# A Mamba and mixture-of-experts layer on one core: experts on sorted tokens, h turned to token-major, inputs made ahead

## The chip, the cores and the metric

The kernel runs on one NeuronCore of one Trainium2 chip. The metric is the device time of one launch in microseconds. Before the change three runs took 2157.15, 2161.23 and 2161.36 us, so the median is 2161.23 us.

## The reference

x is (4, 1024, 256): 4096 tokens of 256 features. After a layer norm without weights the output is x + mamba(xn) + moe(xn).

```python
# mamba, 512 inner channels, 16 states
x_in, z = split(xn @ in_proj_w.T)                      # 512 and 512
x_in = silu(causal_conv4(x_in) + conv_b)
delta_in, B, C = split(x_in @ x_proj_w.T)              # 512, 16, 16
delta = softplus(delta_in @ dt_proj_w.T + dt_proj_b)
h = exp(delta * A) * h + delta * B * x_in              # scan over the 1024 tokens of a sequence
y = sum_over_states(h * C) + D * x_in
mamba = (y * silu(z)) @ out_proj_w.T
# moe, 32 experts of 128 hidden features, 8 chosen per token
w = sigmoid(xn @ Wr + br), the 8 largest kept and divided by their sum
moe = shared_expert(xn) + sum_e w_e * (silu(xn @ Wg_e + bg_e) * (xn @ Wu_e + bu_e)) @ Wd_e + bd_e
```

All tensors are float32.

## The kernel before

Tokens are worked on in 8 chunks of 512, two to a sequence. A chunk is 16 steps, and step s does two things at once: state s of the scan for all 512 channels (four blocks of 128 channels on the partitions, 512 tokens along the free axis), and two experts for all 512 tokens of the chunk. An expert is thus applied to every token and its result is weighted with zero where the token did not choose it. The order in which each engine works is written out by hand; engines meet through semaphores that count.

In a step VectorE forms delta\*x\*B as a product of `du2` in SBUF with the row of B that TensorE has spread over the partitions into the PSUM bank `p_bc` (L1137, two halves of 128x1024). It runs four scans over 512 tokens (L1118), multiplies h with C from `p_bc` (L1160), and for each of two experts adds the bias to the up product and multiplies (L1124), then multiplies with the token weights that were spread into `p_w` (L1131). ScalarE makes the decay exp(delta\*A) for one block at a time into the single bank `p_decay` (L758), and the expert's tanh and copies. GpSimd adds h\*C to y (L561), makes silu (L567) and the low halves of the split hidden values (L573). TensorE runs gate, up and down in three float32r passes per product (L1193, L1345), because each float32 operand is split into a high and a low part.

What the scan of the next chunk needs (layer norm, router, in-projection, convolution, softplus of delta), and what the chunk before still lacks (out-projection, residual), is spread over the 16 steps by the table `FILLS` and by a table per engine. The first chunk's inputs are made by themselves before the first step. Convolution (L945), `softplus_back` (L1047), `softplus_sum` (L1063) and `delta_x` (L1072) are VectorE's part of it. Weights are loaded again in every step from DRAM, where the first chunk has put their split parts (L340, L341 copy the raw weights there first). All DMAs are issued by SP.

```python
def scan(g):
    dve.wait_ge(s_decay, ONE + G * n + g + 1)
    dve.tensor_tensor_scan(h[:, g, :], p_decay[:, :], u_in[:, g, :], h_last[:, s, g:g + 1], ALU.mult, ALU.add)
dve.tensor_tensor(hc[:, :, :], h[:, :, :], all_blocks(p_bc), ALU.mult)
```

Of the kernel before, what the change touches and what calls it, by code (L numbers as in the profile page):

```python
# [6 lines left out]
F32R = mybir.dt.float32r  # L7
ALU = mybir.AluOpType
# [7 lines left out]
HALVES = SEQ // T  # L16
CHUNKS = BATCH * HALVES
# [5 lines left out]
PAD = TAPS - 1  # L23
NE = 32
EN = NE // NS
TOPK = 8
NI = 128
PARTS = 2
ROWS = 8
LN_EPS, SUM_EPS = 1e-5, 1e-9  # L30
BELOW_ALL = -3.3e38


def build_program(nc, io):
    with ExitStack() as ctx:
# [3 lines left out]
        def bank(name):  # L39
            return ctx.enter_context(nc.psum_tensor(name, [P, T], F32))  # L40

        def sem(name):
            return ctx.enter_context(nc.semaphore(name))


        in_w = sb("in_w", [P, PARTS, KM, 2 * DI], F32R)
        dt_fused = sb("dt_fused", [P, G, DI])
        bc_wT = sb("bc_wT", [P, G, 2 * NS])
        out_wT = sb("out_wT", [P, G, DM])
        shared_gu = sb("shared_gu", [P, PARTS, 4 * NI], F32R)  # L50
        shared_dn = sb("shared_dn", [P, 2 * NI])
        router_w = sb("router_w", [P, KM, NE])
        router_b = sb("router_b", [1, NE])
        ones_row = sb("ones_row", [1, P])
        down_b = sb("down_b", [2 * NE, DM])
        shared_down_b = sb("shared_down_b", [P, KM])
        conv_w = sb("conv_w", [P, G, TAPS])
        conv_b = sb("conv_b", [P, G])
        dt_b = sb("dt_b", [P, G])
        a_neg = sb("a_neg", [P, NS * G])  # L60
        half_d = sb("half_d", [P, G])
        gate_b = sb("gate_b", [P, NE + 1])
        half_gate_b = sb("half_gate_b", [P, NE + 1])
        up_b = sb("up_b", [P, NE + 1])
        ident = sb("ident", [P, P])
        pick = sb("pick", [ROWS, ROWS // 2, P], F32R)
        minus_half = sb("minus_half", [P, TT])
        no_past = sb("no_past", [P, G, PAD])


        x_ln = sb("x_ln", [P, TT, DM])
        x_res = sb("x_res", [P, TT, DM])
        stats = sb("stats", [P, TT, 6])
        mean_var = sb("mean_var", [P, TT, 2])
        var_eps = sb("var_eps", [P, TT])
        rstd = sb("rstd", [P, TT])
        xnT = [sb(f"xnT{i}", [P, PARTS, KM, T], F32R) for i in range(2)]
        logits = sb("logits", [P, TT, NE])
        top = sb("top", [P, TT, TOPK])
        without_top = sb("without_top", [P, TT, NE])  # L80
        chosen = sb("chosen", [P, TT, NE])
        aff_e = sb("aff_e", [P, TT, NE])
        aff = sb("aff", [P, TT, NE])
        aff_top = sb("aff_top", [P, TT, NE])
        aff_sum = sb("aff_sum", [P, TT])
# [143 lines left out]

        FILLS = {
# [1222 lines left out]
```

## Time and profile before

| | us | share of the span |
|---|---|---|
| median of three runs | 2161.23 | |
| span of the profiled execution | 2155.8 | |
| TensorE matmul busy | 1892.4 | 88% |
| TensorE weight load busy | 1236.8 | 57% |
| VectorE busy | 1925.6 | 89% |
| ScalarE busy | 1225.5 | 57% |
| GpSimd busy | 1484.3 | 69% |

The profile is of one execution. Its own time is given by its span alone, 2155.8 us from the first to the last instruction; the median of the runs is 5.4 us longer. Busy is the time in which an engine ran at least one instruction, waits and DMA issues left out. Matmuls are pipelined, so that the duration of one is longer than the distance to the next. DMA queues moved 250 MB. The mean granted clock of TensorE was 0.934 of full speed.

### The profile page before, as it was taken

The page shows a single profiled execution, that of the slowest core. Times are in us where ns is not written, and L with a number is a line of the kernel's source. Part 1 is how long each engine was busy: PE and PEld are TensorE (multiplying, and loading weights), DVE is VectorE, ACT ScalarE, POOL GpSimd, SP SyncE. Part 2 cuts the span into 40 slices and gives each one's busy share as a digit, 9 for nine tenths or more (in the row PEclk, how much of TensorE's full clock was granted, in tenths as well). Part 3 has the DMA queues.
Part 4 walks back from the last instruction along what each step waited for, and adds up shares of the span by engine and source line. Part 5 has one row for each costly group of instructions (what it writes and reads, how often), then busy time and mean ns, then how long its engine had stood idle before and what let it go on. Part 6 is the DMA issues. An engine that isn't in the chain of part 4 may idle for free.

```text
span 2155.8 us, 25252 instructions
## 1 busy us (share of the span) xinstructions
PE 1892.4 (88%) x6625; PEld 1236.8 (57%) x6625; DVE 1925.6 (89%) x2003; ACT 1225.5 (57%) x2138; POOL 1484.3 (69%) x911
## 2 busy tenths in 40 slices
PE   6688897989979899798988989899897989979987
PEld 3356554666546655565655665556555666646654
DVE  3599999999899998899989999899989999899995
ACT  2566566555655556456555555556566555655663
POOL 0498798666766668666686667766677666876774
PEclk9898999989989899899998999999998989989998
DMA  9333333223223222223232223223222223223331
GB/s 292 120 153 140 141 157 140 101 107 121 97 98 125 99 103 110 100 99 117 104 121 100 99 99 122 93 101 125 102 107 103 99 99 129 91 101 119 128 124 54
DMA packets 65768, 250.03 MB, mean 116 GB/s; under 512 B 8666, under 2 KB 21946, under 8 KB 48842
## 3 DMA queue, kind: packets, MB, share of 16 engines
q1 hardware_dynamic: 65610, 248.25, 31.5%
q8 instruction: 60, 0.98, 0.2%
q14 instruction: 98, 0.80, 0.1%
HBM read 216.76 MB, written 44.04 MB: 121 GB/s over the span
## 4 chain that ended last, share of the span: by engine, by line
PE 35%; DVE 30%; issue 17%; POOL 8%; ACT 6%; DVEq 1%; POOLq 0%; ACTq 0%
DVE h L1118 9%; PE p_up L1193 8%; PE p_out L1345 7%; PE p_gate L1193 7%; DVE h L1137 6%; DVE act_tile L1124 4%; DVE hc L1160 4%; PE p_side L1193 4%; POOL act_tile L567 3%; PE p_side L1284 3%; DVE scratch L945 3%; ACT p_decay L758 2%; POOL y L561 2%; PE p_side L1225 2%; POOL hid_lo L573 2%
## 5 line engine op out<-in xcount | busy, mean ns | idle before, releaser
L1118 DVE TENSOR_TENSOR_SCAN h<-p_decay,h_last,h 128x512 f32<-128x512 f32 x512 | 655.1, 1280 | 55.2 <-ACT p_decay L758 38.9
L561 POOL TENSOR_TENSOR y<-y,hc 128x1024 f32<-128x1024 f32 x256 | 616.4, 2408 | 112.1 <-DVE hc L1160 78.0
L758 ACT ACTIVATE p_decay<-delta,a_neg 128x512 f32<-128x512 f32 x512 | 352.0, 687 | 431.5 <-DVE h L1118 426.5
L567 POOL TENSOR_TENSOR act_tile<-act_tile,gate_in 128x512 f32<-128x512 f32 x256 | 338.7, 1323 | 351.5 <-ACT act_tile L773 351.5
L1193 PE MATMUL p_up<-xnT,w_gu 128*128 128x512 f32 x1536 | 467.8, 444 | 61.1 <-DVE act_tile L1124 60.7
L1193 PE MATMUL p_gate<-xnT,w_gu 128*128 128x512 f32 x1536 | 431.3, 418 | 12.1 <-ACT gate_in L768 11.2
L1193 PEld LDWEIGHTS p_up<-xnT,w_gu 128*128 128x128 f32 x1536 | 300.2, 207 | 193.5 <-DVE act_tile L1124 109.8
L573 POOL TENSOR_TENSOR hid_lo<-act_tile,hid_hi 128x512 fp32r<-128x512 f32 x256 | 353.0, 1379 | 77.1 <-ACT hid_hi L781 77.0
L1345 PE MATMUL p_out<-hid_hi,w_dn 128*128 128x512 f32 x1024 | 381.1, 414 | 0.2 <-POOL hid_lo L573 0.2
L1193 PEld LDWEIGHTS p_gate<-xnT,w_gu 128*128 128x128 f32 x1536 | 289.4, 196 | 119.1 <-issue 31.3
L1137 DVE TENSOR_TENSOR h<-du,p_bc 128x1024 f32<-128x1024 f32 x256 | 307.6, 1202 | 9.3 <-issue 5.7
L1160 DVE TENSOR_TENSOR hc<-h,p_bc 128x2048 f32<-128x2048 f32 x128 | 292.2, 2283 | 8.3
L1345 PEld LDWEIGHTS p_out<-hid_hi,w_dn 128*128 128x128 f32 x1024 | 207.2, 202 | 57.5 <-issue 6.6
L766 ACT ACTIVATE act_tile<-p_gate,half_gate_b 128x512 f32<-128x512 f32 x256 | 173.2, 676 | 99.2 <-PE p_gate L1193 50.7
L1345 PE MATMUL p_out<-hid_lo,w_dn 128*128 128x512 f32 x512 | 210.3, 411 | 0.0
L1124 DVE SCALAR_TENSOR_TENSOR act_tile<-p_up,up_b,act_tile 128x512 f32<-128x512 f32 x256 | 188.0, 734 | 6.3 <-POOL act_tile L567 6.3
L781 ACT ACTIVATE hid_hi<-act_tile 128x512 fp32r<-128x512 f32 x256 | 159.2, 622 | 58.0 <-DVE act_tile L1131 56.7
L1131 DVE SCALAR_TENSOR_TENSOR act_tile<-act_tile,p_w 128x512 f32<-128x512 f32 x256 | 172.7, 675 | 17.5 <-PE p_w L1337 3.9
L768 ACT ACTIVATE gate_in<-p_gate,gate_b 128x512 f32<-128x512 f32 x256 | 173.7, 678 | 0.0
L773 ACT ACTIVATE act_tile<-act_tile 128x512 f32<-128x512 f32 x256 | 159.2, 622 | 0.0
L1337 PE MATMUL p_w<-rows,pick 8*128 8x512 f32 x256 | 128.5, 502 | 16.4 <-DVE act_tile L1131 15.9
L945 DVE SCALAR_TENSOR_TENSOR scratch<-x_pad,conv_w,scratch 128x512 f32<-128x512 f32 x96 | 112.6, 1173 | 33.8 <-ACT scratch L651 16.6
(128 smaller groups left out, 1854.8 us busy)
## 6 DMA issues: line engine op xcount, KB each, us to landing
w_gu<-gu_store SPq DMA_DIRECT2D x112, 1024.0 KB, 5.4
w_dn<-dn_store SPq DMA_DIRECT2D x112, 512.0 KB, 3.3
gu_store<-w_gu SPq DMA_DIRECT2D x16, 1024.0 KB, 3.9
gu_store<-in_w_gu SPq DMA_DIRECT2D x4, 2048.0 KB, 21.7
w_gu<-gu_store SPq DMA_DIRECT2D x16, 512.0 KB, 4.0
dn_store<-w_dn SPq DMA_DIRECT2D x16, 512.0 KB, 4.7
x_ln<-in_x SPq DMA_DIRECT2D x9, 512.0 KB, 4.7
dn_store<-in_w_dn SPq DMA_DIRECT2D x4, 1024.0 KB, 24.7
```

Source lines behind the costliest of these rows:

```text
L561: pool.tensor_tensor(y[:, blocks, :], y[:, blocks, :], hc[:, blocks, :], ALU.add)\
L567: pool.tensor_tensor(act_tile[j][:, :], act_tile[j][:, :], gate_in[j][:, :], ALU.mult)\
L573: pool.tensor_tensor(hid_lo[j][:, :], act_tile[j][:, :], hid_hi[j][:, :].bitcast(F32), ALU.subtract).then_inc(s_hid_lo, 1)
L758: act.activation(p_decay[:, :], delta[ch.half][:, g, :], ACT.Exp, scale=a_neg[:, s * G + g:s * G + g + 1]).then_inc(s_decay, 1)
L768: act.activation(gate_in[j][:, :], p_gate[:, :], ACT.Identity, bias=gate_b[:, s * EN + j:s * EN + j + 1]).then_inc(s_gate_in, 1)
L945: dve.scalar_tensor_tensor(out=conv[g % 2], in0=tile[:, tap:tap + T], scalar=conv_w[:, g, tap:tap + 1], in1=conv[g % 2], op0=ALU.mult, op1 ...
L1118: dve.tensor_tensor_scan(h[:, g, :], p_decay[:, :], u_in[:, g, :], h_last[:, s, g:g + 1], ALU.mult, ALU.add).then_inc(s_scan, 1)
L1124: dve.scalar_tensor_tensor(out=act_tile[j][:, :], in0=p_up[:, :], scalar=up_b[:, s * EN + j:s * EN + j + 1], in1=act_tile[j][:, :], op0=AL ...
L1137: dve.tensor_tensor(u_in[:, blocks, :], du2[:, blocks, :], all_blocks(p_bc, 2), ALU.mult)\
L1160: dve.tensor_tensor(hc[:, :, :], h[:, :, :], all_blocks(p_bc), ALU.mult).then_inc(s_hc, 1)
L1193: mm = pe.matmul(out[:, :], w, x, start=(start and at == 0), stop=(stop and at == len(passes) - 1))
L1345: mm = pe.matmul(p_out[m][:, :], w_dn[k][:, part, j, m * P:(m + 1) * P], hid[:, :], start=False, stop=(last and part == 1))
```

## The change

The kernel is written anew; the reference that it computes is the same. It has three parts.

Setup for all 4096 tokens. Layer norm, transposes and router run for all 32 tiles of 128 tokens. Counts of the chosen experts are summed with a matmul against a triangle of ones and a scan, so that each choice (token, expert) gets a slot; each expert's slots begin at a multiple of 256, and there are 160 tiles of 256 slots. SP fills the slot buffer `xs_d` in DRAM with padding rows. GpSimd then writes each token's row (256 features, 32 weights, the token's number; 1156 bytes) to its 8 slots, with 256 indirect DMAs of 128 rows. The bias of the routed experts, weighted per token, is stored to `acc_d`.

Mamba inputs for all 8 chunks. In-projection, convolution, softplus, delta\*x and the rows of B are made chunk by chunk and, from the third in `ORDER` on, parked in DRAM. D\*x is turned to token-major and stored as the first term of y.

128 steps. VectorE forms delta\*x\*B from SBUF alone (a DMA has spread B's row over the partitions), scans, and adds to y: TensorE turns h in 16 transposes to token-major, and VectorE adds h\*C with C as a scalar per token. The decay has two PSUM banks, h and the product two SBUF tiles each. The experts run between the scans in gaps, 5 per step: a pair of slot tiles takes 7 gaps, from the loads of rows and of the expert's weights (the expert's number is read into a register of SP) to the scatter that adds the weighted results to `acc_d`, issued by GpSimd. Matmuls are plain float32. z, the shared expert and the out-projection of the chunk before stand in fixed steps (`CHUNK_FILLS`). The last chunk's steps add up the parts and store the output.

```diff
-        FILLS = {
-            (1, "A"): ("post", "out_proj0"), (2, "A"): ("post", "out_proj1"), (2, "B"): ("pre", "xnT0"),
...
+SLOT = 256
+NSLOT = TOKENS * TOPK // SLOT + NE
+PAIRS = NSLOT // 2
+RW = DM + NE + 1
...
+GAPS = 5
+PHASES = 7
...
+            sp.wait_ge(S["pad_row"], 3)
+            some = 20
+            for i in range(0, NSLOT, some):
+                rows = xs_d[i * SLOT:(i + some) * SLOT, :].rearrange("(i h p) r -> h p i r", h=2, p=P)
+                for half in range(2):
+                    sp.dma_start(rows[half], pad_row[:, half:half + 1, :].broadcast_to([P, some, RW]))\
+                      .then_inc(S["pad_fill"], 16)
...
+            for c in range(CHUNKS):
+                sp.wait_ge(S["routed_sb"], 2 * (c + 1))
+                rows = acc_d[0][c * T:(c + 1) * T, :].rearrange("(t p) d -> p t d", p=P)
+                sp.dma_start(rows, routed_b[c % 2]).then_inc(S[f"routed_st{c % 2}"], 16)
...
+            def load_pair(j):
...
+                    expert = expert_of(tile)
+                    by_slot = rows.rearrange("(h p) r -> p h r", p=P)
+                    sp.dma_start(xr[k][:, i, :, :], by_slot[:, :, 0:DM]).then_inc(s_xr[k], 16)
+                    sp.dma_start(gu[k][:, i, :, :], one(io["w_gu"], expert)).then_inc(s_gu[k], 16)
...
+            sp.wait_ge(S["dispatched"], 16 * TILES * TOPK)
...
+            pool.wait_ge(S["pad_fill"], 32 * (NSLOT // 20))
...
+            for t in range(TILES):
+                for k in range(TOPK):
+                    pool.indirect_dma_start(
+                        out=xs_d[:, :], out_offset=bass.IndirectOffsetOnAxis(ap=slot_of[:, t, k:k + 1], axis=0),
+                        in_=xrow[:, t, :], in_offset=None).then_inc(S["dispatched"], 16)
...
+                for half in range(2):
+                    pool.indirect_dma_start(
+                        out=acc_d[i][:, :],
+                        out_offset=bass.IndirectOffsetOnAxis(ap=slot_id[:, j % 4, i, half:half + 1], axis=0),
+                        in_=ys[i][:, half, :], in_offset=None, compute_op=ALU.add).then_inc(S[f"add{i}"], 16)
...
+            act.wait_ge(S["scaled"], SCALED)
+            act.wait_ge(S["routed_st0"], 16 * CHUNKS // 2)
+            act.wait_ge(S["routed_st1"], 16 * CHUNKS // 2)
...
+            def decay(n, g):
...
+                k = G * n + g
+                if k >= 2:
+                    act.wait_ge(S["scan"], k - 1)
...
+                act.activation(bank(k % 2), delta[c % 2][:, g, :], ACT.Exp, scale=a_neg[:, s * G + g:s * G + g + 1])\
...
+            def make_u(n, part):
...
+                dve.tensor_tensor(u[n % 2][:, two, :], du[c % 2][:, two, :],
+                                  brow[:, n % BROWS, :].rearrange("p (o t) -> p o t", o=1).broadcast_to([P, 2, T]),
+                                  ALU.mult).then_inc(S["u"], 1)
...
+            def add_y(n, tt):
...
+                dve.scalar_tensor_tensor(out=out, in0=bank(2 + tt % 2), scalar=bc_all[:, TT * c + tt, NS + s:NS + s + 1],
+                                         in1=out, op0=ALU.mult, op1=ALU.add).then_inc(S["y"], 1)
...
+            for n in range(STEPS):
+                for g in range(G):
+                    scan(n, g)
+                    if g % 2 and n + 1 < STEPS:
+                        make_u(n + 1, g // 2)
+                    if g == 0 and n >= 2:
+                        add_y(n - 2, TT - 1)
+                    if g > 0 and n >= 1:
+                        add_y(n - 1, g - 1)
+                    gap(GAPS * n + g)
+                    if g == 2:
+                        chunk_work(n)
+                gap(GAPS * n + 4)
...
+            def turn_h(n, tt):
+                k = TT * n + tt
+                pe.wait_ge(S["scan"], G * (n + 1))
+                if k >= 2:
+                    pe.wait_ge(S["y"], k - 1)
+                for g in range(G):
+                    mm = pe.transpose(bank(2 + tt % 2)[:, g * P:(g + 1) * P], h[n % 2][:, g, tt * P:(tt + 1) * P],
...
+            def gate_or_up(j, i, up):
+                out = bank(5 if up else 4)[:, i * SLOT:(i + 1) * SLOT]
+                cols = slice(NI, 2 * NI) if up else slice(0, NI)
+                pe.matmul(out, bias_hl[j % 2][:, i, cols], ones_r[:, :], start=True, stop=False)
+                for k in range(KM):
+                    mm = pe.matmul(out, gu[j % 2][:, i, k, cols], xT[:, i, k, :], start=False, stop=(k == KM - 1))
```

## Rows read from the trace of the kernel before

**Rows 1.** The page, part 1: busy us (share of the span) x instructions.

```profile
PE 1892.4 (88%) x6625; PEld 1236.8 (57%) x6625; DVE 1925.6 (89%) x2003; ACT 1225.5 (57%) x2138; POOL 1484.3 (69%) x911
```

**Rows 2.** The list of waits: who waits for whom, us, times, longest.

```profile
ACT p_decay L758 <- DVE h L1118: 426.5, 292, 6.8
```

**Rows 3.** Timeline of VectorE, last chunk: start, us, instruction. One step apart.

```profile
2104.54 1.21 DVE L1137 TENSOR_TENSOR h<-du,p_bc 128x1024 f32<-128x1024 f32 x1
...
2117.16 1.21 DVE L1137 TENSOR_TENSOR h<-du,p_bc 128x1024 f32<-128x1024 f32 x1
```

**Rows 4.** Groups by line: count, busy us, mean ns, idle us before and releaser.

```profile
L1118 DVE TENSOR_TENSOR_SCAN h<-p_decay,h_last,h 128x512 f32<-128x512 f32 x512 | 655.1, 1280 | 55.2 <-ACT p_decay L758 38.9
L758 ACT ACTIVATE p_decay<-delta,a_neg 128x512 f32<-128x512 f32 x512 | 352.0, 687 | 431.5 <-DVE h L1118 426.5 <-issue 3.8
L1137 DVE TENSOR_TENSOR h<-du,p_bc 128x1024 f32<-128x1024 f32 x256 | 307.6, 1202 | 9.3 <-issue 5.7 <-PE p_bc L1353 2.9 <-DVE h_last L1106 0.7
L1160 DVE TENSOR_TENSOR hc<-h,p_bc 128x2048 f32<-128x2048 f32 x128 | 292.2, 2283 | 8.3
L1124 DVE SCALAR_TENSOR_TENSOR act_tile<-p_up,up_b,act_tile 128x512 f32<-128x512 f32 x256 | 188.0, 734 | 6.3 <-POOL act_tile L567 6.3
L1131 DVE SCALAR_TENSOR_TENSOR act_tile<-act_tile,p_w 128x512 f32<-128x512 f32 x256 | 172.7, 675 | 17.5 <-PE p_w L1337 3.9
L925 DVE SCALAR_TENSOR_TENSOR z_gate<-z_tanh,p_side 128x512 f32<-128x512 f32 x32 | 21.8, 682 | 19.8 <-ACT z_tanh L671 19.8
L1063 DVE TENSOR_TENSOR delta<-delta,scratch 128x2048 f32<-128x2048 f32 x8 | 26.3, 3294 | 2.4 <-ACT scratch L712 2.4
L907 DVE TENSOR_TENSOR o_area<-p_side,o_area 128x512 f32<-128x512 f32 x16 | 11.0, 688 | 18.4 <-PE p_side L1225 18.4
```

**Rows 5.** Timeline of VectorE in the start: first convolution, first product for a scan.

```profile
34.16 2.33 DVE L945 SCALAR_TENSOR_TENSOR scratch<-x_pad,conv_w,scratch 128x512 f32<-128x512 f32 x3 [8.18 <-ACT x_pad L645]
...
93.19 1.22 DVE L1137 TENSOR_TENSOR h<-du,p_bc 128x1024 f32<-128x1024 f32 x1
```

**Rows 6.** Timeline of VectorE at the end: last step operation, last addition.

```profile
2129.17 0.69 DVE L1131 SCALAR_TENSOR_TENSOR act_tile<-act_tile,p_w 128x512 f32<-128x512 f32 x1
...
2151.34 0.69 DVE L915 TENSOR_TENSOR o_area<-p_side,x_res 128x512 f32<-128x512 f32 x1 [0.75 <-PE p_side L1244]
```

**Rows 7.** Timeline of TensorE: float32 of 512 columns, of 32, and transposes.

```profile
20.72 3.60 PE L1181 MATMUL p_up<-hc,sp_e 128*128 128x512 f32 x8
24.15 3.60 PE L1181 MATMUL p_w<-hc,sp_e 128*128 128x512 f32 x8
...
34.60 1.08 PE L1269 MATMUL p_side<-router_w,xnT 128*128 128x32 f32 x8
...
2149.23 0.63 PE L1244 MATMUL p_side<-ident,o_area 128*128 128x128 f32 x4 [0.88 <-DVE o_area L907]
```

**Rows 8.** Timeline of SP's queue: one DMA issue.

```profile
2.24 0.43 SPq L325 DMA_DIRECT2D hc<-in_dt_wT  x1
```

**Rows 9.** Groups by line, GpSimd.

```profile
L561 POOL TENSOR_TENSOR y<-y,hc 128x1024 f32<-128x1024 f32 x256 | 616.4, 2408 | 112.1 <-DVE hc L1160 78.0 <-ACT y L624 33.9
...
L567 POOL TENSOR_TENSOR act_tile<-act_tile,gate_in 128x512 f32<-128x512 f32 x256 | 338.7, 1323 | 351.5 <-ACT act_tile L773 351.5
```

**Rows 10.** Timeline of VectorE in the start: the first addition of L1063.

```profile
87.67 2.29 DVE L1063 TENSOR_TENSOR delta<-delta,scratch 128x2048 f32<-128x2048 f32 x1 [2.43 <-ACT scratch L712]
```

**Rows 11.** Stretches of the start: length, TensorE clock, DMA share, GB/s.

```profile
17.00:22.00 5.00, 1.00 0.85 171
...
27.00:32.00 5.00, 1.00 1.06 329
```

**Rows 12.** Timeline of TensorE, and a stretch: length, engines' busy us (count), clock, DMA, GB/s.

```profile
963.77 2.93 PE L1193 MATMUL p_up<-xnT,w_gu 128*128 128x512 f32 x6 [0.61 <-DVE act_tile L1124]
...
1007.50 1.66 PE L1193 MATMUL p_up<-xnT,w_gu 128*128 128x512 f32 x6
...
870.20:873.60 3.40, 0.00 (x0) 0.00 (x0) 3.40 (x3) 1.10 (x2) 2.21 (x1) 0.93 0.01 2
873.60:880.40 6.80, 6.79 (x16) 5.09 (x17) 3.70 (x5) 1.93 (x4) 5.30 (x4) 0.53 0.07 17
```

More of the change, by code:

```diff
@@ L604, in _ @@
+            for tt in range(TT):
+                gate_y(CHUNKS - 1, tt)
         @block.scalar
         def _(act):
[L606 to L618 removed]
@@ L1305, in _ @@
-            table = {at: [(kind, fill(name, products[name]))] for at, (kind, name) in FILLS.items()}
-            table[(3, "A")] += [("once", fuse), ("once", constants)]
-            table[(9, "A")].append(("once", fused))
-            table[(0, "down")] = [("own", biases)]
-            table[(SHARED_DOWN_STEP, "A")] = [("own", shared_down)]
-            def sides(ch):
-                alone(table)(ch)
-                if ch is start:
-                    pe.wait_ge(s_row_b0, ONE + 16)
-                    pe.matmul(p_bc[:, :], pick[0:2, 0, :], row_b0[:, :], start=True, stop=True).then_inc(s_b, 1)
@@ L1400, in _, with turn_xn @@
-            all_chunks(pe, sides, steps)
+            pe.wait_ge(S["ident"], 16)
+            pe.wait_ge(S["router"], 32)
+            def turn_xn(c):
+                pe.wait_ge(S["xn"], TT * (c + 1))
+                for k in range(KM):
+                    f = KM * c + k
+                    if f >= 4:
+                        pe.wait_ge(S["xnT"], f - 3)
+                    for t in range(TT):
+                        mm = pe.transpose(bank(f % 4)[:, t * P:(t + 1) * P], xrow[:, TT * c + t, k * P:(k + 1) * P],
+                                          ident[:, :])
+                    mm.then_inc(S["xn_turned"], 1)
@@ new lines, in router @@
+            def router(c):
+                pe.wait_ge(S["xnT"], KM * (c + 1))
+                pe.wait_ge(S["pad_row"], 5)
+                for t in range(TT * c, TT * c + TT):
+                    out = bank(4 + c // 4)[:, (t % 16) * NE:(t % 16 + 1) * NE]
+                    for k in range(KM):
+                        pe.matmul(out, xnT[:, k, t * P:(t + 1) * P], router_w[:, k, :], start=(k == 0), stop=False)
+                    mm = pe.matmul(out, ones[0:1, :], router_b[:, :], start=False, stop=True)
+                mm.then_inc(S["logit_fill"], 1)
@@ new lines, in _ @@
+            turn_xn(0)
+            for c in range(1, CHUNKS):
+                turn_xn(c)
+                router(c - 1)
+            router(CHUNKS - 1)
+            pe.wait_ge(S["factors"], 32)
+            pe.wait_ge(S["xnT"], KM * CHUNKS)
+            for g in range(G):
+                if g >= 2:
+                    pe.wait_ge(S["fused"], g - 1)
+                for j in range(G):
+                    mm = pe.matmul(bank(2 + g % 2), x_w[:, j, g * P:(g + 1) * P], dt_wT[:, j, :],
+                                   start=(j == 0), stop=(j == G - 1))
+                mm.then_inc(S["fuse"], 1)
@@ L1403 @@
+            for tt in range(TT):
+                turn_h(STEPS - 1, tt)
+            for name, c, i in LAST_FILLS:
+                if name == "yzT":
+                    turn_yz(c, i)
+                else:
+                    out_proj(c, i)
 def kernel(**inputs):
```

2115 lines of the change are left out of this document (1021 added, 1094 removed), and 8 rows, old and new, of the table FILLS.

## The prediction

> **What bounds the kernel now.** I read the busy shares first: VectorE is at 89% and TensorE at 88% [rows 1], so the shares alone don't decide. The list of waits does: the longest by far is ScalarE's decay waiting for VectorE's scan, 426.5 us [rows 2]; ScalarE is held by VectorE. Then the timeline of VectorE, in the last chunk, where a step has no work beside it: the product for the scan starts at 2104.54 and again at 2117.16, so a bare step lasts 12.62 us [rows 3], and that is the sum of its own eleven instructions, 2 products, 4 scans, 4 expert operations and the product with C: 2 x 1.202 + 4 x 1.280 + 2 x 0.734 + 2 x 0.675 + 2.283 = 12.63 [rows 4]. A bare step is VectorE, end to end. 128 steps, the chunks' side work spread between them, fill the stretch from 93 to 2130 us [rows 5, 6]. The span is 2155.8 us; the runs' median, 2161.23, is 5.4 above it, so I sum in span time and add 5.4.
>
> The change takes VectorE work out of a step, but moves two things out of the steps' cover: the inputs of all chunks are made before the first step, and tokens are sorted by expert through DRAM. The sum has three stretches: start, dispatch beside input making, and the 128 steps.
>
> **The 128 steps.** VectorE per step: 4 scans (4 x 1.280), 2 products of 128x1024 (2 x 1.202) and 4 additions to y, each a scalar_tensor_tensor with a pointer scalar and one PSUM operand, as the expert operation of 734 ns (4 x 0.734) [rows 4]: 10.46 us. Gone are the product with C (2.28) and four expert operations (2.82). 128 x 10.46 = 1339. Expert work is now per pair of tiles: 160 tiles of 256 slots (4096 x 8 / 256 + 32) are 80 pairs with 2 operations of 128x512, 0.68 each [rows 4]: 109. Per chunk 6 such operations, and 4 of 128x256 (0.41, an estimate from the 0.688 of twice the size): 46. The last additions, 16 of 128x1024 [rows 4]: 19. Sum 1513.
> Waits: of VectorE's idle time its scans hold 55.2 us, most of it on the decay [rows 4]; the decay now has two PSUM banks instead of one, so that goes. Late next is what TensorE hands over: h turned, four parts per step through two banks. I take 34 us for all waits (0.27 a step), between 0 (a bare step has none) and 97 (the idle time ahead of the five VectorE groups of a step, kept as it is [rows 4]). 1547.
> Beside it: TensorE. A float32 matmul of 512 columns is two instructions; 8 of these show 3.60 us, 3.43 start to start with the next group, so 0.86 a matmul and 0.43 at 256 columns; 4 transposes take 0.63 [rows 7]. Per step 16 transposes, 2.5; per pair 12 matmuls of 256 columns, 4 bias matmuls (0.25 each, an estimate) and 8 transposes, 7.4; per chunk z, shared expert, out-projection and transposes, 22.5. 128 x 2.5 + 80 x 7.4 + 8 x 22.5 = 1092, or 8.5 us per step beside 12.1: hidden at the full clock. ScalarE: 4 decays of 0.687 [rows 4] and about 3 us more, hidden. SP issues 12 DMAs per pair and one per step at 0.43 [rows 8], about 4.1 us a step with nothing counted for the expert numbers it reads, hidden up to 12.1. GpSimd: 4 adding scatters per pair, at its dearest row 9.6 us [rows 9] of the 17 of a pair.
> A rule weighed: VectorE's addition of two SBUF tensors of 2048 elements took 2.29 us in the start, where GpSimd stood still [rows 10], and 3.29 in the mean, where GpSimd mostly computes beside it [rows 4]; the new product for the scan has two SBUF operands (before, one was in PSUM), and GpSimd's arithmetic is gone from the steps. The Trainium skill (SBUF — State Buffer, section "SBUF: two separate sides") calls the port pair that both share an exclusive lock, held against a VectorE instruction with two SBUF inputs only by a GpSimd instruction that reads SBUF. By that rule the product stays at 1.2 us unless a scatter counts as such a reader; at 1 us per 2048 elements and scatters in a quarter of the steps' time that would be 33 us, and 2126 in all, of the same sign.
>
> **Start to the first scatter.** SP loads x, factors and weights (9 MB), then writes padding over the whole slot buffer: 160 x 256 rows of 1156 bytes, 47.3 MB, and GpSimd waits for all of it. The copies in the start of before ran at 329 GB/s in a full stretch and at 171 in their first one [rows 11]. At 320: 2 (first issue) + 30 + 148 = 180; at 171, 309 with the loads as they were. Layer norm, router and ranking lie beside it; the whole serial start of one chunk took 93 us [rows 5], and theirs, in all eight chunks at once, would have to pass 180 to be seen.
> **Dispatch.** 256 indirect DMAs of 128 rows, one after the other on GpSimd. The trace has no such instruction. Below: an issue on SP, 0.43 [rows 8]; above: GpSimd's 2.41 for 128x1024 [rows 9]. I take 1.3, GpSimd's own 1.32 for 128x512 [rows 9]: the nearest row that is GpSimd's. 256 x 1.3 = 333, from 180 to 513; landing and the first loads 8: 521.
> **Input making** runs beside it. It can't start before the 8 stores of the routed bias, which stand on SP behind the padding and the zeros of the sum (4.5 MB, 14 us): 180 + 14 + two round trips 6 + 8 stores at 2.5 (estimate) = 220. Per chunk TensorE has 24 matmuls of 512 columns (20.6), 32 short instructions (8 take 1.08) and 20 transposes [rows 7]: 28. VectorE: 4 x (2.33 for three taps [rows 5] + 4 x 0.68) + 2 x 2.29 = 24.8. ScalarE: some 36 activations of 0.69 [rows 4], 25. I take 31. The other end is a chunk with nothing overlapped, 59 us from the first convolution to the first product in before's start [rows 5]. First chunk 14, last 22: 220 + 14 + 7 x 31 + 22 = 473, under the dispatch by 40. At 59 a chunk it would end near 670 and itself set the start of the steps.
> **End.** From VectorE's last step operation to its last addition 22 us [rows 6]; the new tail (turn h, gate on GpSimd, turn, project, add) is of like length: 20.
>
> **Sum.** 521 + 1547 + 20 = 2088, plus 5.4: 2093 us, 3% faster. The steps shorten from 2037 to 1547; the start grows from 93 to 521 and gives most of it back.
>
> **The rivals.**
> 1. Scatters under 1.15 us: input making sets the start, at 481, and the time is 2053. For it: an issue on SP costs 0.43.
> 2. The other side: a scatter costs as much as GpSimd's large instruction. At 2.41 the last ends at 797 and the steps start at 805: 2377, slower by 10%. It decides from (2155.8 - 20 - 1547 - 8 - 180) / 256 = 1.57 us each. For it: GpSimd's rows are the dearest of any engine for their size, and each scatter has 128 addresses to make; against: nothing in the trace.
> 3. TensorE's clock. After a stretch with TensorE idle six matmuls took 2.93 us where six at the full clock take 1.66, and the granted clock from 873.60 to 880.40 was 0.53, mostly the 1.2 GHz level [rows 12]. The new steps have fewer matmuls and more transposes. At the lower level throughout, 8.5 x 1.77 = 15.0 a step, 1925 in all: 2471, slower. It decides where the mean stretch passes 12.1 / 8.5 = 1.42. Against: a slower TensorE is also a busier one.
> The Trainium skill (TensorE: Matmul & The Clock Gate, section "Part 4: PE-mode transpose") says that transposes don't count as busy for the clock gate; by that rule stretches with transposes alone fall to the lower level, and this rival's time stands; no run here shows it yet.
> 4. Padding at 171 GB/s (its rows are 1156 bytes): 129 more, 2222; or input making at 59 a chunk: the steps start at 678 and the time is 2250. Both slower.
> 5. That the change saves no expert work: padding makes 40960 slots of 32768 choices, a quarter more than needed, but 160 passes of 256 tokens stand against 256 of 512 before. It is in the sum above and has no chance of its own.
>
> **How the numbers follow.** Forecast (scatters of 1.15 to 1.57, steps by VectorE) 0.38, its own range 2050 to 2160; rival 1 0.18; rival 2 0.17; rival 3 0.12; rival 4 0.15. About 0.2% is what a measurement of this kernel can tell from no change. Faster: rival 1 and 0.36 of the forecast, 0.54; same: 0.02 of the forecast and 0.01 of rival 4, 0.03; slower: 0.43. The range starts at rival 1 with no waits and input making at TensorE's 28 a chunk (445 + 1480 + 15: 1940) and takes most of rivals 2 and 4, to 2340; scatters over 2.25 us and the worst of rival 3 are left out.
>
> **What would show it.** Padding: the DMAs busy and engines idle to about 180, GpSimd's first scatter right behind. Dispatch: 256 scatters of 1.3 us ending near 513, and TensorE's first turn of expert rows behind the last. Steps: VectorE over 95% busy, 12.1 us a step, 11 in those after the experts' end near step 115. The prediction is wrong if the first step starts past 560, if VectorE waits for TensorE or SP in most steps, or if the product for the scan takes over 1.3 us.

## The result, and the profile after

The changed kernel took 2003.55 us (median of four runs, 1999.01 to 2013.05) where the kernel before took 2161.3 in the same session: a ratio of 0.9269, 95% interval 0.9239 to 0.9299, so 7.3% faster. The prediction said 2093 us, 3% faster: the direction was right and the time lies in the stated range, 1940 to 2340, but the gain is more than twice the one forecast. The profiled execution of the changed kernel has a span of 1997.2 us; all times below are of spans, unless a median is named.

The page of the changed kernel: the busy line as in [rows 1], then the busy tenths of VectorE and the granted clock of TensorE in 40 slices of 50 us:

```profile
PE 1535.1 (77%) x6792; PEld 1071.6 (54%) x6792; DVE 1643.7 (82%) x2083; ACT 833.2 (42%) x1537; POOL 870.5 (44%) x637
...
DVE  5420167677369999999899999999999999999996
...
PEclk9955589888779999999999999999999999996766
```

VectorE's busy time went from 1925.6 to 1643.7 us [rows 1]; the first eleven slices are the start, the other 29 the steps. From the thirteenth slice on VectorE is at nine tenths or more, one slice and the last excepted, and so is TensorE's clock until the experts end.

The groups by line that answer to [rows 4] (line, engine, operation, tiles, shapes, count, busy us, mean ns of one, idle us before and what ended it):

```profile
L952 DVE SCALAR_TENSOR_TENSOR late<-banks,bc_all,late 128x512 f32<-128x512 f32 x512 | 374.7, 732 | 1.2 <-PE banks L1182 1.0
...
L941 DVE TENSOR_TENSOR_SCAN wide<-banks,h_last,wide 128x512 f32<-128x512 f32 x256 | 325.4, 1271 | 3.2 <-PE banks L1182 3.2
L923 DVE TENSOR_TENSOR wide<-dd,brow 128x1024 f32<-128x1024 f32 x256 | 319.0, 1246 | 0.0
L941 DVE TENSOR_TENSOR_SCAN wide<-banks,wide 128x512 f32<-128x512 f32 x256 | 309.9, 1212 | 33.7 <-ACT banks L665 26.9 <-PE banks L1182 6.7
L514 POOL DMA_INDIRECT xs_d<-moe,slot_of x256 | 276.7, 1081 | 242.8 <-DMA xs_d<-moe 158.5 <-issue 84.3
```

The two forms of L941 are the scan, L923 is the product for it, L952 the addition to y, and L514 the scatter of the dispatch. The scans' idle time ahead, 55.2 us in [rows 4], is 36.9, and 25.6 of it is the one wait ahead of the first scan.

The timeline of VectorE in the changed kernel, where the start ends and at the last addition to y (start, us, instruction, idle time ahead and what ended it):

```profile
535.91 2.35 DVE L923 TENSOR_TENSOR wide<-dd,brow 128x1024 f32<-128x1024 f32 x2
563.88 2.34 DVE L941 TENSOR_TENSOR_SCAN wide<-banks,wide 128x512 f32<-128x512 f32 x2 [25.62 <-ACT banks L665]
...
1977.64 1.60 DVE L952 SCALAR_TENSOR_TENSOR late<-banks,bc_all,late 128x512 f32<-128x512 f32 x2 [0.42 <-PE banks L1182]
```

Input making ends at 536, the first scan starts at 563.9, and the last addition to y ends at 1979.2. So the span is a start of 564, steps of 1415 and an end of 18; the prediction had 521, 1547 and 20. The start was 43 us dearer than forecast, the steps 132 us cheaper.

The stretch of the steps in the changed kernel (length, busy us of PE, PEld, DVE, ACT and POOL with counts, clock, DMA share, GB/s):

```profile
564.00:1976.00 1412.00, 1149.58 (x5525) 829.71 (x5524) 1377.38 (x1525) 625.97 (x1201) 575.12 (x348) 0.94 0.69 158
```

VectorE stood for 35 us of 1412: the forecast of its waits was 34. But from the first scan to the last addition to y, 1415 us, the durations of its instructions add up to 1496 us (all rows of its timeline; the groups above hold 1329 of them, the two expert operations 108), and they lie in 1380 us of busy time. They overlap by some 116 us. That is nearly the whole miss in the steps.

### The profile page after: what moved, and what is told of

Same layout as the page of the kernel before. It is cut to its first block, busy times and chain, and to the rows that moved or that the text cites. A ratio compares the mean times of both kernels' runs of the same rounds, so it can differ in the third digit from the quotient of the medians.

```text
span 1997.2 us, 25116 instructions
## 1 busy us (share of the span) xinstructions
PE 1535.1 (77%) x6792; PEld 1071.6 (54%) x6792; DVE 1643.7 (82%) x2083; ACT 833.2 (42%) x1537; POOL 870.5 (44%) x637
## 4 chain that ended last, share of the span: by engine, by line
DVE 34%; issue 20%; PE 18%; POOL 14%; SPq 8%; DMA 2%; ACT 2%; DVEq 1%; ACTq 0%; POOLq 0%
POOL xs_d L514 14%; DVE wide L941 12%; DVE late L952 10%; DVE wide L923 8%; SPq L316 7%; PE banks L1206 5%; PE banks L1182 3%; PE banks L1215 3%; PE banks L1255 2%; DVE moe L959 2%; DVE moe L967 2%; PE banks L1262 1%; PE banks L1204 1%; DMA xs_d<-moe 1%; PE banks L1273 1%
## 5 line engine op out<-in xcount | busy, mean ns | idle before, releaser
L525 POOL DMA_INDIRECT acc_d<-moe,slot_id x320 | 539.2, 1685 | 693.8 <-ACT moe L694 609.5
L1182 PE MATMUL banks<-ident,wide 128*128 128x128 f32 x2048 | 334.5, 290 | 224.3 <-DVE late L952 221.2
L665 ACT ACTIVATE banks<-dd,a_neg 128x512 f32<-128x512 f32 x512 | 350.6, 690 | 189.0 <-DVE wide L941 188.2
L514 POOL DMA_INDIRECT xs_d<-moe,slot_of x256 | 276.7, 1081 | 242.8 <-DMA xs_d<-moe 158.5
L952 DVE SCALAR_TENSOR_TENSOR late<-banks,bc_all,late 128x512 f32<-128x512 f32 x512 | 374.7, 732 | 1.2 <-PE banks L1182 1.0
L1206 PE MATMUL banks<-moe 128*128 128x256 f32 x1280 | 367.1, 410 | 0.0
L941 DVE TENSOR_TENSOR_SCAN wide<-banks,wide 128x512 f32<-128x512 f32 x256 | 309.9, 1212 | 33.7 <-ACT banks L665 26.9
L941 DVE TENSOR_TENSOR_SCAN wide<-banks,h_last,wide 128x512 f32<-128x512 f32 x256 | 325.4, 1271 | 3.2 <-PE banks L1182 3.2
L923 DVE TENSOR_TENSOR wide<-dd,brow 128x1024 f32<-128x1024 f32 x256 | 319.0, 1246 | 0.0
L1206 PEld LDWEIGHTS banks<-moe 128*128 128x128 f32 x1280 | 219.8, 191 | 59.1 <-issue 1.6
L1215 PE MATMUL banks<-moe 128*128 128x256 f32 x640 | 167.4, 406 | 18.0 <-ACT moe L678 6.7
L1215 PEld LDWEIGHTS banks<-moe 128*128 128x128 f32 x640 | 123.1, 204 | 38.4 <-ACT moe L678 7.9
L534 POOL TENSOR_TENSOR late<-late 128x512 f32<-128x512 f32 x32 | 53.1, 1780 | 154.6 <-DVE late L952 154.6
```

Of the source, the lines that this page charges most:

```text
L514: pool.indirect_dma_start(out=xs_d[:, :], out_offset=bass.IndirectOffsetOnAxis(ap=slot_of[:, t, k:k + 1], axis=0), in_=xrow[:, t, :], in_o ...
L525: pool.indirect_dma_start(out=acc_d[i][:, :], out_offset=bass.IndirectOffsetOnAxis(ap=slot_id[:, j % 4, i, half:half + 1], axis=0), in_=ys ...
L665: act.activation(bank(k % 2), delta[c % 2][:, g, :], ACT.Exp, scale=a_neg[:, s * G + g:s * G + g + 1])\
L923: dve.tensor_tensor(u[n % 2][:, two, :], du[c % 2][:, two, :], brow[:, n % BROWS, :].rearrange("p (o t) -> p o t", o=1).broadcast_to([P, 2 ...
L941: dve.tensor_tensor_scan(h[n % 2][:, g, :], bank(k % 2), u[n % 2][:, g, :], first, ALU.mult, ALU.add)\
L952: dve.scalar_tensor_tensor(out=out, in0=bank(2 + tt % 2), scalar=bc_all[:, TT * c + tt, NS + s:NS + s + 1], in1=out, op0=ALU.mult, op1=ALU ...
```

## Where a step's time was mis-sized

The ten instructions between the two products of [rows 3], in the kernel before, written out; with the first of these products they are the eleven of a step (timeline of VectorE):

```profile
2105.79 1.28 DVE L1118 TENSOR_TENSOR_SCAN h<-p_decay,h_last,h 128x512 f32<-128x512 f32 x1
2106.99 1.19 DVE L1137 TENSOR_TENSOR h<-du,p_bc 128x1024 f32<-128x1024 f32 x1
2108.11 1.27 DVE L1118 TENSOR_TENSOR_SCAN h<-p_decay,h_last,h 128x512 f32<-128x512 f32 x1
2109.30 0.72 DVE L1124 SCALAR_TENSOR_TENSOR act_tile<-p_up,up_b,act_tile 128x512 f32<-128x512 f32 x1
2110.14 1.28 DVE L1118 TENSOR_TENSOR_SCAN h<-p_decay,h_last,h 128x512 f32<-128x512 f32 x1
2111.34 0.66 DVE L1131 SCALAR_TENSOR_TENSOR act_tile<-act_tile,p_w 128x512 f32<-128x512 f32 x1
2112.18 1.28 DVE L1118 TENSOR_TENSOR_SCAN h<-p_decay,h_last,h 128x512 f32<-128x512 f32 x1 [0.18 <-ACT p_decay L758]
2113.50 2.29 DVE L1160 TENSOR_TENSOR hc<-h,p_bc 128x2048 f32<-128x2048 f32 x1
2115.70 0.75 DVE L1124 SCALAR_TENSOR_TENSOR act_tile<-p_up,up_b,act_tile 128x512 f32<-128x512 f32 x1
2116.55 0.69 DVE L1131 SCALAR_TENSOR_TENSOR act_tile<-act_tile,p_w 128x512 f32<-128x512 f32 x1
```

Read the starts, not the durations. The scan at 2105.79 lasts 1.28 and the next instruction, which does not read it, starts after 1.20: 0.08 before the recorded end. The scan at 2112.18 also lasts 1.28, but the product with C reads it and starts after 1.32. The short operation at 2109.30 lasts 0.72 and the scan behind it starts after 0.84; that one waits for its decay (e2_onebank below). In this step the six overlaps make 0.48 us (0.08, 0.07, 0.08, 0.08, 0.09, 0.08) and the five gaps 0.48 too (0.04, 0.12, 0.18, 0.04, 0.10). That the durations added up to the step's length, 12.63 to 12.62, was a coincidence of overlaps and gaps of equal size, and the prediction took it for a proof that durations can be added.

A step of the changed code without expert work (from experiment e7_head8 below, where eight of them stand alone; timeline of VectorE):

```profile
484.99 1.21 DVE L930 TENSOR_TENSOR wide<-dd,brow 128x1024 f32<-128x1024 f32 x1
486.11 0.75 DVE L959 SCALAR_TENSOR_TENSOR late<-banks,bc_all,late 128x512 f32<-128x512 f32 x1
486.77 1.22 DVE L948 TENSOR_TENSOR_SCAN wide<-banks,wide 128x512 f32<-128x512 f32 x1
487.90 0.73 DVE L959 SCALAR_TENSOR_TENSOR late<-banks,bc_all,late 128x512 f32<-128x512 f32 x1
488.54 1.22 DVE L948 TENSOR_TENSOR_SCAN wide<-banks,wide 128x512 f32<-128x512 f32 x1
489.67 1.20 DVE L930 TENSOR_TENSOR wide<-dd,brow 128x1024 f32<-128x1024 f32 x1
```

This is half a step, from one product to the next: 4.68 us by the starts, where the five durations add up to 5.13. Nothing here reads what its neighbour has just written, and each start is 0.09 ahead of the end before it. A bare step is 9.36 us, not 10.26.

## The experiments

Theory S: the price of an instruction on VectorE is the distance from its start to the next start, which is 0.08 us less than the recorded duration unless the next one has to wait for it; the order of the change has no such neighbours. Its rival D: durations are the price, and the gain came from waits. For the start: theory G, the dispatch alone holds the first step; I, input making stands right behind it (C, the later statement of it, with the two chains named). The letters of the other theories are explained in the expectation of each run.

**Neighbours that depend (e1_dep).** In VectorE's loop (the two products made ahead of the loop go):

```diff
-                    scan(n, g)
-                    if g % 2 and n + 1 < STEPS:
-                        make_u(n + 1, g // 2)
+                    if g % 2 == 0:
+                        make_u(n, g // 2)
+                    scan(n, g)
```

> The changed kernel with one thing moved: each product delta*x*B is made directly ahead of the scan that reads it (two such pairs a step), not half a step earlier. The same instructions, the same count, the whole computation. Theory S (an instruction of VectorE that does not read what its neighbour has just written starts some 0.08 us before the neighbour's recorded end, so the price of a step is the spacing of the starts, not the sum of the durations): in the trace of the changed kernel a product is followed after 1.12 us by an instruction that does not read it; in the trace of before a scan stood 1.25 us behind the product that it read. 128 steps x 2 x 0.13 = 33 us more, a span near 2030. Theory D (the sum of the durations is the price, and the gain over the forecast lies elsewhere, in waits that went): no change, 1997, within 5.

Measured: 2039.41 us, ratio 0.9434 (0.9407 to 0.9461), 36 us above the changed kernel. The timeline of VectorE in it:

```profile
1002.52 1.22 DVE L923 TENSOR_TENSOR wide<-dd,brow 128x1024 f32<-128x1024 f32 x1
1003.84 1.22 DVE L941 TENSOR_TENSOR_SCAN wide<-banks,wide 128x512 f32<-128x512 f32 x1
```

The scan starts 1.32 us after the product that it reads, where 1.12 was the rule. From the first to the last scan 1462 us pass in place of 1409, so 53 more: 34 of idle time that was not there, 15 of overlap lost, the rest in the durations; this execution's start happened to be 11 us shorter (below). Theory S holds, D falls: the same instructions in the same number cost 36 us more by their order alone. The price of a pair was put at 0.13 and is 0.19 in the median (1.31 against 1.12); 256 pairs at 0.19 make 49 of the 53 us.

**One decay bank (e2_onebank).** In ScalarE's and VectorE's code:

```diff
-                if k >= 2:
-                    act.wait_ge(S["scan"], k - 1)
+                if k >= 1:
+                    act.wait_ge(S["scan"], k)
...
-                act.activation(bank(k % 2), delta[c % 2][:, g, :], ACT.Exp, scale=a_neg[:, s * G + g:s * G + g + 1])\
+                act.activation(bank(0), delta[c % 2][:, g, :], ACT.Exp, scale=a_neg[:, s * G + g:s * G + g + 1])\
...
-                dve.tensor_tensor_scan(h[n % 2][:, g, :], bank(k % 2), u[n % 2][:, g, :], first, ALU.mult, ALU.add)\
+                dve.tensor_tensor_scan(h[n % 2][:, g, :], bank(0), u[n % 2][:, g, :], first, ALU.mult, ALU.add)\
```

> The changed kernel with one PSUM bank for the decay in place of two, so that each decay waits for the scan before it, as in the kernel before; the whole computation. Theory W (the second bank takes real waits out of a step): in before, from the end of a scan to the start of the next one 0.76 us passed where one short instruction stood between; in the changed kernel two of the four scans of a step have only a 0.73 us addition to y between them and stand 1.78 to 1.85 us apart. At 2.0 to 2.05 apart that is 2 x 0.2 x 128 = 51 us more, up to 100 where ScalarE is in the middle of expert work when the decay falls due: a span of 2048 to 2100. Theory N (VectorE's other work between the scans covers the decay anyhow): within 10 us of 1997.

Measured: 2042.95 us, ratio 0.9463 (0.9441 to 0.9486); from first to last scan 1461 us, 53 more than with two banks. The timeline of VectorE:

```profile
1015.83 1.22 DVE L941 TENSOR_TENSOR_SCAN wide<-banks,wide 128x512 f32<-128x512 f32 x1 [0.28 <-PE banks L1182]
1016.97 0.73 DVE L952 SCALAR_TENSOR_TENSOR late<-banks,bc_all,late 128x512 f32<-128x512 f32 x1
1017.81 1.22 DVE L941 TENSOR_TENSOR_SCAN wide<-banks,wide 128x512 f32<-128x512 f32 x1
```

Two scans with one addition between them stand 1.98 us apart, and the scan starts 0.84 after the addition, as in the kernel before (2109.30 to 2110.14), in place of 0.66. So the second bank removed real waits, theory W, and the prediction's sentence that this wait goes is borne out. By the rows' starts, 39 of these 53 us are idle time (74 in place of 35) and 9 are lost overlaps.

**Half the dispatch (e3_half).**

```diff
-                for k in range(TOPK):
+                for k in range(TOPK // 2):
...
-            sp.wait_ge(S["dispatched"], 16 * TILES * TOPK)
+            sp.wait_ge(S["dispatched"], 16 * TILES * TOPK // 2)
```

> Half of the dispatch left out: only the first four of each token's eight choices are scattered to the slot buffer (128 indirect DMAs, not 256); the other slots keep their padding, and everything behind works on them as before. Theory G (the dispatch alone holds the first step): the last scatter ends near 192 + 180 = 372, the first step starts near 385, and the span is some 180 us shorter, 1817. Theory I (input making stands right behind it: it ended at 536 where the dispatch ended at 552): the first step moves from 564 to some 545 only, and the span is 15 to 30 us shorter, 1967 to 1982.

Measured: 1982.8 us, ratio 0.9168 (0.9126 to 0.9211), 21 us below the changed kernel. The scatters of this run (durations in ns, minimum, median and maximum; first and last start), and VectorE's timeline:

```profile
L514 POOL DMA_INDIRECT xs_d<-moe,slot_of x128: 956/961/2906, 180.2 to 351.9; - x128
```

```profile
523.83 2.29 DVE L912 TENSOR_TENSOR dd<-dd,wide 128x2048 f32<-128x2048 f32 x1
...
537.98 2.34 DVE L941 TENSOR_TENSOR_SCAN wide<-banks,wide 128x512 f32<-128x512 f32 x2 [9.58 <-ACT banks L665]
```

The dispatch ended at 353, 200 us earlier, and the first scan stands at 538, right behind input making. Theory I holds.

**Input making earlier (e4_early).** SP's stores of the routed bias, of y's first part and of B's rows are issued by ScalarE instead, behind the activation that makes each:

```diff
-                sp.wait_ge(S["routed_sb"], 2 * (c + 1))
...
-                sp.dma_start(rows, routed_b[c % 2]).then_inc(S[f"routed_st{c % 2}"], 16)
...
+                act.wait_ge(S["routed_sb"], 2 * (c + 1))
...
+                act.dma_start(rows, routed_b[c % 2]).then_inc(S[f"routed_st{c % 2}"], 16)
```

> The stores of the routed bias, of the first part of y and of the rows of B are issued from ScalarE's queue in place of SP's, so they no longer stand behind the padding; the whole computation. Both theories: input making starts near 150 to 170 in place of 238 and ends near 450 to 470. Theory G (the dispatch holds the first step): the first step stays behind the last scatter; the scatters made after input making has ended take 1.26 us each in place of 1.41, so the last ends at 535 to 552, and the span is 0 to 17 us shorter. Theory I (input making holds the first step): the first step starts near 470, some 95 us earlier, a span near 1900. A third way: routed stores share the DMA engines with the padding, which then ends later than 192; each us of that is a us more.

Measured: 1998.67 us, ratio 0.9261 (0.9221 to 0.9300): no change from the changed kernel that the intervals can tell. VectorE's timeline:

```profile
160.63 2.32 DVE L875 SCALAR_TENSOR_TENSOR wide<-banks,conv_w,wide 128x511 f32<-128x511 f32 x3 [45.69 <-ACT wide L600]
...
462.09 2.29 DVE L909 TENSOR_TENSOR dd<-dd,wide 128x2048 f32<-128x2048 f32 x1
...
558.80 2.34 DVE L938 TENSOR_TENSOR_SCAN wide<-banks,wide 128x512 f32<-128x512 f32 x2 [92.14 <-ACT banks L662]
```

Input making's convolution starts at 161 in place of 243, its last product ends at 464 in place of 536, and the first scan waits until 559 for the dispatch, whose last scatter starts at 547. So each chain covers the other. The third way of the expectation stays open: the first scatter started at 189.0 here, and at 178.4 to 180.8 in e1_dep, e2_onebank and e3_half (last section).

**Both at once (e6_early_half).** The edits of e4_early and e3_half together.

> Both covers of the start taken off at once: the three stores on ScalarE's queue as in e4_early, and half of the dispatch left out as in e3_half (each token's last four choices are not scattered). Theory C (the start is the later of two chains of almost the same length, dispatch and input making, so each edit alone gave 20 us or less and only both together move the first step): input making ends near 465, the dispatch near 355, the first step starts near 475, some 85 us earlier than in the changed kernel, a span near 1910. Theory P (something else holds the first step near 540, such as the loads or the DMA queues): a span above 1970.

Measured: 1918.76 us, ratio 0.8902 (0.8859 to 0.8946); the profiled span is 1910.7. VectorE's timeline:

```profile
478.39 2.34 DVE L938 TENSOR_TENSOR_SCAN wide<-banks,wide 128x512 f32<-128x512 f32 x2 [10.11 <-ACT banks L662]
```

That is 85 us less than the changed kernel's median, where each edit alone gave 21 and 5, and the first scan stands 85 us earlier. Theory C holds; P falls.

**Experts set later (e7_head8, e8_head4).** e4_early's edit, the whole dispatch, and

```diff
+HEAD = 8
 def place(q):
-    return divmod(q, PHASES)
+    return divmod(q - GAPS * HEAD, PHASES) if q >= GAPS * HEAD else (-9, 99)
```

with the first loads and turns of expert rows moved to step HEAD, and the last additions HEAD steps later, those beyond the last step between the additions of the last projection. e8_head4 has HEAD = 4.

> The whole computation. As e4_early, and the expert work is set 8 steps later, so that the steps start when the inputs are made and the dispatch runs beside the first 8; the last additions move behind the last step, between the additions of the last projection. Theory C: the first step starts near 475 in place of 564; 8 steps without expert work take 8 x 9.5 = 76, the experts start near 555 behind the dispatch; the other steps as before; five of the eight last additions now lie in the tail with their loads, 5 to 7 us each, so the tail grows by 15 to 30: 1997 - 85 + 25 = 1937, between 1915 and 1960. A rival: the products (two SBUF operands) and the scatters hold each other up, as the 2048-element operations of input making and the scatters did (2.0 to 2.9 us for a scatter where 0.96 is the rule); 17 products of 1.2 us beside 68 scatters would then delay the dispatch by up to 20 and the first steps by up to 10 us: 1950 to 1970.

> As e7_head8 with 4 steps ahead of the expert work in place of 8; the whole computation. Theory C: the first step starts near 475, four bare steps take 38, then the fifth waits for the dispatch until some 555; so 38 us are gained less one last addition in the tail, some 5: a span near 1965. If it comes out as e7_head8 does, it is not the dispatch that the steps wait for.

Measured: e7_head8 1949.14 us, ratio 0.9013 (0.8995 to 0.9031); e8_head4 1966.99, ratio 0.9106 (0.9087 to 0.9125). e7_head8 is the fastest whole kernel of the case, 2.7% under the changed kernel's median. VectorE's timeline in it:

```profile
466.65 2.33 DVE L948 TENSOR_TENSOR_SCAN wide<-banks,wide 128x512 f32<-128x512 f32 x2
...
537.59 0.75 DVE L959 SCALAR_TENSOR_TENSOR late<-banks,bc_all,late 128x512 f32<-128x512 f32 x1
570.63 1.22 DVE L948 TENSOR_TENSOR_SCAN wide<-banks,wide 128x512 f32<-128x512 f32 x1 [32.30 <-ACT banks L671]
...
1924.53 1.22 DVE L1005 TENSOR_TENSOR moe<-moe 128x1024 f32<-128x1024 f32 x1 [6.52 <-DMA moe<-part_d]
```

The first scan stands at 467; the eight bare steps end at 538 and VectorE waits 32 us for the dispatch (64 us in e8_head4, so it is the dispatch that the steps wait for). The medians lie 12 and 2 us above theory C's spans. At the end four of the last additions wait 4.8 to 6.5 us each for their loads. The rival of e7_head8, products and scatters holding each other up, had a range that begins at 1950, so the time alone does not rule it out. The rows show it in one direction only: the products in the bare steps keep 1.20 to 1.21, and the last scatter starts at 559 where it started at 547 in e4_early.

**Experts faster (e9_six12).** e7_head8 with HEAD = 12, GAPS = 6 and a sixth call of each engine's gap in a step; the last additions stay where the change has them.

> The whole computation. As e7_head8 with 12 steps ahead of the expert work, and six phases of expert work a step in place of five, so that the experts end near step 107 and the last additions stand inside the steps again. Theory V (VectorE's spacing sets the step): 12 bare steps take 12 x 9.36 = 112 and cover the dispatch (465 to 570), the steps with experts take VectorE 9.36 + 6/7 x 1.20 + chunk work 0.3 = 10.7, the work of VectorE in all is the same 1409, so the span is 466 + 1409 + 22 = 1897, up to 1910. Theory T (TensorE becomes the bound of a step with experts): it was busy 9.5 us of 11.0 in the steps of the changed kernel at five phases; at six it has 9.5 + 1.1 = 10.6 us or, with the waits between its groups, some 11.5 to 12; 95 such steps are 75 to 120 us longer, a span of 1970 to 2010.

Measured: 1957.94 us, ratio 0.9065 (0.9040 to 0.9091), slower than e7_head8. VectorE's groups from 600 to 1400, then that stretch:

```profile
L957 DVE SCALAR_TENSOR_TENSOR late<-banks,bc_all,late 128x512 f32<-128x512 f32 x273 | 200.0, 733 | 0.0
L946 DVE TENSOR_TENSOR_SCAN wide<-banks,h_last,wide 128x512 f32<-128x512 f32 x135 | 171.9, 1274 | 13.4 <-ACT banks L668 12.6 <-PE banks L1188 0.7
...
L946 DVE TENSOR_TENSOR_SCAN wide<-banks,wide 128x512 f32<-128x512 f32 x138 | 167.5, 1213 | 20.9 <-ACT banks L668 19.1 <-PE banks L1188 1.8
```

```profile
600.00:1400.00 800.00, 717.26 (x3529) 526.12 (x3527) 748.27 (x839) 379.67 (x750) 409.11 (x248) 0.98 0.80 178
```

273 additions to y are 68.25 steps, 11.72 us each, where the changed kernel had 11.0 and theory V forecast 10.7. VectorE stood for 52 of 800 us, most of it ahead of scans that waited for a decay; TensorE was busy for 717, or 10.5 a step. Neither span was hit; the length that theory T gave a step, 11.5 to 12, was. The gain of the covered dispatch and the shorter tail was given back in the steps. The trace shows why the decays came late (VectorE's list of waits over the whole span: the scans' wait for ScalarE's decay, us, times, longest):

```profile
DVE wide L946 <- ACT banks L668: 35.7, 43, 5.5
```

Of these waits 34, with 31.7 us, lie between 600 and 1400. Ahead of each of these decays ScalarE's unbroken run of work had begun with an activation of the expert or chunk work that had itself waited: for a matmul where 18.7 of the 31.7 us were lost, for an adding scatter to land or for slot numbers where 13.0 were. In the changed kernel one decay in the same stretch was waited for, for 0.5 us. So ScalarE, held in its fixed order by work ahead of the decay, passed the wait on to VectorE; no run with another order tests it.

## Why the prediction was wrong, by its steps

- **The 128 steps: the step that failed.** Its term "VectorE per step: 4 scans (4 x 1.280), 2 products (2 x 1.202) and 4 additions to y (4 x 0.734): 10.46" sums durations. The durations were right within 6% each and 1% in all (scans 1.271 and 1.212, products 1.246, additions 0.732; 1496 us against 1513 with the last additions), and the waits were right (35 against 34; 15 of them stood ahead of the out-projection's additions and 11 ahead of scans). But a bare step takes 9.36, because the starts stand closer than the durations say: 116 us of overlap in the steps, forecast as none. The step that the sum was checked with showed it [rows 3], had its inner starts been read; it also has waits (0.12 and 0.18 us ahead of two scans), where the text says that a bare step has none. With no waits the sum gives 1513 and the steps took 1415, so the lower end of 0 for the waits was no lower end of the steps.
- **Start to the first scatter:** 180 forecast, 192 measured; 178 to 192 in the runs profiled.
- **Dispatch:** 1.3 us a scatter forecast. 0.96 of instruction and 0.30 of issue make 1.265 alone; in the mean 1.41 from start to start, so 361 us in place of 333. Most of the excess of 37 over 1.265 each is explained below. Landing and first loads took 11 in place of 8. The first step stood at 564 in place of 521 (12, 28 and 3), and by the prediction's own mark ("past 560") this part was wrong.
- **Input making:** 220 to 473 forecast, 238 to 536 measured, 34.2 us a chunk in place of 31. The eight stores ahead of it, 2.5 us each by an estimate without a row, took 31.8 us in SP's queue, 4.0 each. Input making ended 16 us before the dispatch's last scatter started, where the prediction had 40. Rival 1, in which input making sets the start, lay that near; e3_half brings it about.
- **TensorE and SP:** hidden, as said. TensorE was busy 1026 of 1200 us from 600 to 1800 (three stretches summed), 9.4 us of 11.0 a step against 8.5; its instructions for a pair of slot tiles were busy 9.3 us, where the sum has 7.4. e9_six12 shows how little room is left.
- **Rivals 2, 3 and 4** didn't come: the scatters' mean of 1.41 stayed under 1.57, the clock was at 0.97 to 0.99 in the steps with experts, where [rows 12] had a stretch at 0.53, the first scatter started at 192 and not at 309, and a chunk took 34.2 and not 59.
- **The rule weighed** (below): the products took 1.246 in the mean, so 11 us more than at 1.202, in place of 33. That GpSimd's arithmetic is gone from the steps was not so: 32 multiplications for the gate stayed (53 us), and beside them the products were lengthened, not beside scatters.
- **End:** 20 forecast, 18 measured.

Together: 2088 + 43 - 17 - 116 + 1 - 2 = 1997. The dearer start hid a third of what the steps gained. The forecast's own conditions came true (scatters of 1.15 to 1.57, steps by VectorE), yet the time lies 46 us under its own range of 2050 to 2160. That it lies in the stated range is luck: the low end belongs to a start at 460, which didn't come. It is also added up wrongly, from 445, 1480 and 15; the prediction's own terms, rival 1 at 28 us a chunk and no waits, give 460 + 1513 + 20 + 5.4 = 1998, 5 us under the measured time.

## What to carry to other kernels

On an engine that is the bound, price an instruction by the distance between starts, taken once from a neighbour that depends on it and once from one that does not, and check a sum against the inner rows of a step and not against its length alone. Order work so that no instruction reads what the one before it wrote: here that order was worth 36 us with no instruction saved. Where two chains of like length meet, shorten both or neither.

## What the runs showed of the hardware

**A scatter that begins while VectorE reads two SBUF tensors waits for it.** GpSimd's timeline of the changed kernel, and VectorE's in the same stretch:

```profile
328.81 2.90 POOL L514 DMA_INDIRECT xs_d<-moe,slot_of  x1 [0.30 <-issue]
332.01 2.02 POOL L514 DMA_INDIRECT xs_d<-moe,slot_of  x1 [0.30 <-issue]
```

```profile
328.59 2.29 DVE L907 TENSOR_TENSOR dd<-dd,late 128x2048 f32<-128x2048 f32 x1 [2.18 <-ACT late L652]
330.91 2.29 DVE L912 TENSOR_TENSOR dd<-dd,wide 128x2048 f32<-128x2048 f32 x1
```

A scatter takes 0.96 alone, and 2.90 and 2.02 beside two operations of 2.29 that read two SBUF tensors of 2048 elements. Forty of the 256 scatters stand over 1.35 us from the next; 38 of them ran beside such an operation and hold 33 of the 37 us of excess. One gap of 4.59 us, with VectorE idle, isn't explained. In the steps the adding scatters (L525) take 1.685 in the mean, and their rows show when: the 149 beside no product take 1.56 (1.55 to 1.58), and the 74 that began while a product was running each ended 1.43 us in the median (1.42 to 1.55) behind that product's end. The scatter at 1117.99 below shows it: the product that begins with it ends at 1119.19, the scatter 1.42 later. Where a product began after the scatter had (94 scatters, GpSimd's arithmetic not beside them), both kept their time, 1.56 and 1.20 in the median. The Trainium skill (SBUF — State Buffer, section "SBUF: two separate sides") describes this for a VectorE operation in a two-port mode: a DMA issued from GpSimd's queue has its descriptors written by GpSimd, which is locked out of the shared port pair meanwhile. The trace agrees, and shows the same for operations that read two SBUF tensors.

**The other way round it does not hold for a scatter.** GpSimd's timeline again, then VectorE's; in the first row of each a scatter and a product begin together:

```profile
1117.99 2.62 POOL L525 DMA_INDIRECT acc_d<-moe,slot_id  x1 [0.31 <-issue]
1120.92 1.55 POOL L525 DMA_INDIRECT acc_d<-moe,slot_id  x1 [0.30 <-issue]
1121.92 3.07 POOL L534 TENSOR_TENSOR late<-late 128x512 f32<-128x512 f32 x2
```

```profile
1117.99 1.20 DVE L923 TENSOR_TENSOR wide<-dd,brow 128x1024 f32<-128x1024 f32 x1
...
1122.80 3.29 DVE L923 TENSOR_TENSOR wide<-dd,brow 128x1024 f32<-128x1024 f32 x1
```

The product that takes 3.29 began in the middle of GpSimd's multiplication for the gate (L534, two instructions in that row), which reads two SBUF tensors itself. In the steps nine products took over 1.4 us, each beside L534. The 124 that ran beside scatters alone took 1.20 in the mean and 1.23 at most, as the 119 with GpSimd idle did (1.20 and 1.20). So a scatter did not count as a reader that holds VectorE up.

**TensorE's clock in bare steps.** The first eight steps of e7_head8, where TensorE only turns h:

```profile
480.00:530.00 50.00, 23.12 (x87) 15.13 (x85) 50.00 (x54) 15.30 (x27) 37.80 (x31) 0.50 0.33 115
```

TensorE was busy for 23 of 50 us, with transposes alone, and the granted clock was 0.50, the 1.2 GHz level. It had fallen ahead of them, while TensorE stood for 19.6 us at the end of input making, and did not rise until the experts began. Four transposes took 1.09 us there and 0.63 at the full clock [rows 7]. VectorE was busy throughout, so it cost nothing. This is what rival 3 weighed for stretches of transposes alone; whether the transposes or the time without work kept the clock down, the run does not tell.

**The padding's end varies.** GpSimd's first scatter, which waits for the padding, started at 178.4, 180.2, 180.8 and 192.1 in the four profiled executions with the three stores on SP's queue, the changed kernel's being the last of these, and at 188.7, 188.9, 189.0, 189.7 and 189.8 in the five with the stores on ScalarE's queue. So stores beside the padding may cost it some 9 us, the third way of e4_early; the changed kernel's own 192.1, without them, has no explanation here. A difference of 10 us between the starts of two single executions can thus not be put down to an edit.
